# Attention and mixture-of-experts layer: FFN weight loads a step earlier, zero rows over eleven steps, first loads of routing within attention

## What was changed

- The raw rows of unit k are loaded in the step before the one in which they were loaded (`AHEAD` 1 instead of 0), so two steps ahead of their transposes; the first unit now belongs to step 16 instead of 8, the last to step 56.
- The zero rows are written three blocks a step in steps 4 to 14, one block ahead of the transpose of the second half of the heads and two behind it.
- The loads of the first tokens and of the late down weights are issued by attention: the tokens in the last step of the last sequence but one, the down weights in two halves in the last two steps.
- For that, `raw` and `p_parts` lie in `x1`, the first and second tile of routing's tokens, and `wo_hi`, `wq_hi`, `wkv_hi`, `wq_lo`, `wkv_lo` lie in `xt`. The experts' ring `x_in` also moves into `x1`. No arithmetic changes.

```diff
@@ attention
-        p_parts = sb("p_parts", [P, KVS, 2, G, P], fp16)
-        raw = sb("raw", [P, DEEP, 2 * D], fp32)
...
-        FIRST_FILL, LAST_FILL = 2 * STEPS, -(-(2 * STEPS + len(units)) // STEPS) * STEPS
+        FIRST_FILL = 4 * STEPS
+        LAST_FILL = -(-(FIRST_FILL + len(units)) // STEPS) * STEPS
...
-            AHEAD = 0
+            AHEAD = 1
+            FIRST_CLEAR, CLEARS = STEPS, 3
 
-            def clear_spare(part):
+            def clear_spare(k, n):
 
-                if part == 0:
+                if k == 0:
                     sp.wait_ge(s_raw_clear, 1)
-                n = len(spare_rows) // STEPS
-                for rows in spare_rows[part * n:(part + 1) * n if part < STEPS - 1 else None]:
+                for rows in spare_rows[k:k + n]:
                     sp.dma_start(rows, raw[:, 0, 0:D].bitcast(fp16)).then_inc(s_spare, 16)
+
+            def load_tokens():
+
+                sp.wait_ge(s_stored, 16 * (n_seq - 2))
+                sp.wait_ge(s_raw_t, len(units))
+                where, source, landed = early_loads[0]
+                sp.dma_start(where, source).then_inc(landed, 16)
+
+            def load_downs(k):
+
+                if k == 1:
+                    sp.wait_ge(s_proj, per_step(n_seq - 1, STEPS, TT, 0))
+                where, source, landed = early_loads[k]
+                sp.dma_start(where, source).then_inc(landed, 16)
...
                     turn_probs(b, p)
-                    if 1 <= b * STEPS + p <= STEPS:
-                        clear_spare(b * STEPS + p - 1)
+                    cleared = (b * STEPS + p - FIRST_CLEAR) * CLEARS
+                    if 0 <= cleared < len(spare_rows):
+                        clear_spare(cleared, 1)
                     if is_step(b, p + 1):
                         turn_heads(b, p + 1, 1)
+                    if 0 <= cleared < len(spare_rows):
+                        clear_spare(cleared + 1, CLEARS - 1)
...
                         load_weights(fill_of(b, p + AHEAD))
                     if p == 0 and b:
                         load_residual(b)
+                    if p == STEPS - 1 and b == n_seq - 2:
+                        load_tokens()
+                    if p >= STEPS - 2 and b == n_seq - 1:
+                        load_downs(p - (STEPS - 2) + 1)
@@ moe_blocks
+        room = xt[:].rearrange("p g s c n -> p (g s c n)")
+        raw = x1[:, 0].rearrange("p t d -> p (t d)").rearrange("p (a n) -> p a n", a=2)
+        p_parts = x1[:, 1].rearrange("p t d -> p (t d)").bitcast(fp16).rearrange("p (j s g n) -> p j s g n", j=2, s=2, n=P)
...
+        early_loads = [(x1[:, 0], x1_rows[:, 0:GT], s_x1[0])]
...
@@ routing, SyncE
-                load(0)
-                for i in range(0, LATE_DOWNS, 4):
-                    part = down[ATTENTION_DOWNS + i:ATTENTION_DOWNS + i + 4].rearrange("e (t p) i -> p (e t) i", p=P)
-                    sp.dma_start(raw[:, i:i + 4].rearrange("p e t i -> p (e t) i"), part).then_inc(s_raw[i // 4], 16)
                 load(1)
                 load(2)
```

More of the change, by code:

```diff
@@ L14, in attention @@
 def attention(nc, x, w_q, w_kv, w_o, rope, x1_dram, x1_moments, n_seq, ident32, ident16, units, stages, spare,
-              spare_rows):
+              spare_rows, room, raw, p_parts, s_raw_t, early_loads):
     fp32, fp16, bf16 = mybir.dt.float32, mybir.dt.float16, mybir.dt.bfloat16
@@ L71, in attention @@
         wo_stage = wo_stage.rearrange("p (k d) -> p k d", d=D)
-        wq_hi, wq_lo = sb("wq_hi", [P, DB, HQ * DH], fp16), sb("wq_lo", [P, DB, HQ * DH], fp16)
-        wkv_hi, wkv_lo = sb("wkv_hi", [P, DB, 2 * HK * DH], fp16), sb("wkv_lo", [P, DB, 2 * HK * DH], fp16)
-        wo_hi, wo_lo = sb("wo_hi", [P, KT, D], fp16), sb("wo_lo", [P, KT, D], fp16)
+        wo_hi = room[:, 0:sizes[2]].rearrange("p (k d) -> p k d", d=D)
+        first, halves = sizes[2], []
+        for n in sizes[:2] * 2:
+            halves.append(room[:, first:first + n].rearrange("p (c n) -> p c n", c=DB))
+            first += n
+        wq_hi, wkv_hi, wq_lo, wkv_lo = halves
+        wo_lo = sb("wo_lo", [P, KT, D], fp16)
         table = sb("table", [P, TT, 2, DH], fp32)
@@ L127, in attention @@
         s_raw, s_raw_clear, s_spare = [sem(f"s_raw{i}") for i in range(DEEP)], sem("s_raw_clear"), sem("s_spare")
-        s_raw_t, s_raw_hi, s_raw_lo = sem("s_raw_t"), sem("s_raw_hi"), sem("s_raw_lo")
+        s_raw_hi, s_raw_lo = sem("s_raw_hi"), sem("s_raw_lo")
         s_xn, s_xn_hi, s_xn_lo = sem("s_xn"), sem("s_xn_hi"), sem("s_xn_lo")
@@ L1003, in moe_blocks @@
         late_downs = dn_all[:, ATTENTION_DOWNS:].rearrange("p e s n -> p (e s n)").bitcast(fp32)
-        attention(nc, *ATTENTION["operands"], ident32, ident16, units, stages, late_downs, spare_rows)
+        x1_rows = x1_dram.rearrange("b (t p) d -> p (b t) d", p=P)
+        x1 = kept("x1", [P, 2, GT, D], fp32)
+        xt = kept("xt", [P, GROUPS, 2, DB, N], fp16)
+        room = xt[:].rearrange("p g s c n -> p (g s c n)")
+        raw = x1[:, 0].rearrange("p t d -> p (t d)").rearrange("p (a n) -> p a n", a=2)
+        p_parts = x1[:, 1].rearrange("p t d -> p (t d)").bitcast(fp16).rearrange("p (j s g n) -> p j s g n", j=2, s=2, n=P)
+        LATE_DOWNS = E - ATTENTION_DOWNS
+        down_raw = xt[:, GROUPS - 3:].rearrange("p g s c n -> p (g s c n)").bitcast(fp32)[:, 0:LATE_DOWNS * DB * I]            .rearrange("p (e t i) -> p e t i", e=LATE_DOWNS, t=DB)
+        s_x1 = [keep.enter_context(nc.semaphore(f"r_x1_{i}")) for i in range(2)]
+        s_down_raw = [keep.enter_context(nc.semaphore(f"r_raw{i}")) for i in range(2)]
+        s_turned_in = keep.enter_context(nc.semaphore("s_raw_t"))
+        early_loads = [(x1[:, 0], x1_rows[:, 0:GT], s_x1[0])]
+        for i in range(2):
+            first, n = i * (LATE_DOWNS // 2), LATE_DOWNS // 2
+            early_loads.append((down_raw[:, first:first + n].rearrange("p e t i -> p (e t) i"),
+                                down[ATTENTION_DOWNS + first:ATTENTION_DOWNS + first + n].rearrange("e (t p) i -> p (e t) i", p=P),
+                                s_down_raw[i]))
+        attention(nc, *ATTENTION["operands"], ident32, ident16, units, stages, late_downs, spare_rows, room, raw, p_parts,
+                  s_turned_in, early_loads)
         places = kept("places", [P, TILES * TOPK], fp32)
@@ L1020, in moe_blocks @@
         slot_rows = kept("slot_rows", [1, SLOT_TILES], i32)
-        xt = kept("xt", [P, GROUPS, 2, DB, N], fp16)
         base_early = kept("base_early", [P, EARLY, GT, D], fp32)
@@ L1073, in high_hidden @@
             return act.activation(h_hi[0:n, k], h[0:n, m % 2], ACT.Copy)
-        x1_rows = x1_dram.rearrange("b (t p) d -> p (b t) d", p=P)
         out_rows = out.rearrange("b (t p) d -> p (b t) d", p=P)
@@ L1089, in moe_blocks @@
             DEEP = 3
[L1090 to L1093, removed]
             choices = sb("choices", [P, TILES * TOPK], fp32)
@@ L1123, in moe_blocks @@
             downs = [pb("downs0"), pb("downs1")]
-            s_residual, s_x1, s_rough = sem("r_residual"), [sem("r_x1_0"), sem("r_x1_1")], sem("r_rough")
+            s_residual, s_rough = sem("r_residual"), sem("r_rough")
             s_rstd, s_xn, s_rows_hi, s_rows = sem("r_rstd"), sem("r_xn"), sem("r_rows_hi"), sem("r_rows")
@@ L1134, in moe_blocks @@
             s_passed = sem("r_passed")
-            s_const, s_raw = sem("r_const"), [sem("r_raw0"), sem("r_raw1")]
+            s_const = sem("r_const")
             s_raw_t, s_raw_hi, s_raw_lo = sem("r_raw_t"), sem("r_raw_hi"), sem("r_raw_lo")
@@ L1555, in turn_down @@
                     if i % 4 == 0:
-                        pe.wait_ge(s_raw[i // 4], 16)
+                        pe.wait_ge(s_down_raw[i // 4], 16)
                     if i >= 4:
@@ L1561, in turn_down @@
                             last = pe.transpose(raw_banks[i % 4][0:HB, b * D + t * P:b * D + (t + 1) * P],
-                                                raw[:, i, t, b * HB:(b + 1) * HB], ident32[:])
+                                                down_raw[:, i, t, b * HB:(b + 1) * HB], ident32[:])
                     last.then_inc(s_raw_t, 1)
@@ L1623, in moe_blocks @@
             base_late = sb("base_late", [P, LATE, GT, D], fp32)
-            x_in = sb("e_x_in", [P, RING, 2 * D], fp16)
+            x_in = x1[:, 0].rearrange("p t d -> p (t d)").bitcast(fp16).rearrange("p (r n) -> p r n", r=RING)
             ext = sb("e_xt", [P, 2, 2, DB, P], fp16)
```

## The program it belongs to

```python
x = x + attn(layernorm(x), Wq, Wkv, Wo)
y = layernorm(x)
probs = softmax(y @ gate_w.T); w, idx = top_k(probs, 4); w = w / w.sum(-1)
shared = (silu_mul(y @ shared_gate_up.T) @ shared_down.T) * sigmoid(y @ shared_gate_vec.T)
sparse = sum over experts e of (silu_mul(y @ expert_gate_up[e].T) @ expert_down[e].T) * combine[:, e]
x = x + shared + sparse
```

## Where the time went without the edit

| | |
|---|---|
| time, median of 3 | 1773.15 us (1770.48 to 1775.17) |
| profiled execution | 1766.5 us, span 1764.7 us |
| busy share PE, DVE, ACT, POOL | 89%, 68%, 73%, 64% |
| mean granted clock of TensorE | 0.954 |
| attention, routing's first load | last store of attention at 1103.69 us, first load of routing at 1106.25 us |
| TensorE's waits for raw FFN weights in attention | 10, of 3.6 to 4.3 us, 38.2 us in all |
| issue of eight stores of zero rows | 4.26 to 5.42 us in each of steps 1 to 4 |
| four steps with a load each, from 275.52 us | 67.0 us |
| four steps without a load, from 878.14 us | 60.9 us |
| TensorE's wait for the late down weights, from the start of routing | 10.51 us, until 1113.45 us |

### One profiled run, no edit

The page is one execution under the profiler, slowest core; times in us unless marked ns, Lnnn a source line. Parts: engine busy times, 40 slices in busy tenths (PEclk is TensorE's granted clock), DMA queues, the critical chain, the costliest instruction groups (busy, mean ns, idle before and its releaser), DMA issues. The chain is left out here.

```text
span 1764.7 us, 40867 instructions
## 1 busy us (share of the span) xinstructions
PE 1568.5 (89%) x12354; PEld 1065.1 (60%) x12355; DVE 1207.1 (68%) x2736; ACT 1296.6 (73%) x4435; POOL 1125.3 (64%) x1197
## 2 busy tenths in 40 slices
PE   4878999999999999998999997578796999999995
PEld 2555665666766666665666665344454777777753
DVE  5656877877877877877887875566564444457756
ACT  4778988988988988988999997444433666666641
POOL 4767977877877877887888985266660000056546
PEclk8989999999999999999999999899998999999998
DMA  7455555555555556656556553533333333368733
GB/s 173 95 120 127 102 106 104 108 103 114 107 111 114 108 108 120 106 107 123 96 99 110 108 97 69 177 110 115 136 134 101 124 123 121 122 188 235 226 111 117
DMA packets 460871, 215.15 MB, mean 122 GB/s; under 512 B 363313, under 2 KB 451266, under 8 KB 460738
## 3 DMA queue, kind: packets, MB, share of 16 engines
q1 hardware_dynamic: 448450, 179.84, 44.9%
q0 software_dynamic: 12288, 33.57, 6.3%
HBM read 70.73 MB, written 54.53 MB: 71 GB/s over the span
## 5 line engine op out<-in xcount | busy, mean ns | idle before, releaser
L360 POOL TENSOR_TENSOR probs<-probs,inverse 128x512 f32<-128x512 f32 x384 | 439.2, 1157 | 65.8 <-DVE inverse L650 65.8
L474 ACT ACTIVATE probs<-scores,bias 128x128 f32<-128x128 f32 (+1 forms) x1024 | 419.5, 418 | 12.5
L644 DVE TENSOR_REDUCE negmax<-scores 128x2 f32<-128x512 f32 (+1 forms) x384 | 258.0, 681 | 155.3 <-PE scores L812 154.3
L1664 POOL DMA_INDIRECT xt<-expert_results,placeu_all x128 | 124.7, 974 | 303.7 <-DMA expert_results<-e_y 258.2
L341 POOL TENSOR_TENSOR rotated<-products 128x320 f32<-128x320 f32 x256 | 221.4, 886 | 58.7 <-DVE products L623 58.7
L812 PE MATMUL scores<-heads_t 128*128 128x128 f16 (+1 forms) x2048 | 239.4, 251 | 0.0
L348 POOL TENSOR_TENSOR stacked<-rotated,stacked 128x640 f16<-128x640 f32 x128 | 180.0, 1406 | 92.2 <-ACT stacked L459 92.1
L623 DVE TENSOR_TENSOR products<-proj,table 128x640 f32<-128x640 f32 x256 | 198.1, 814 | 46.9 <-PE proj L792 46.7
L791 PE MATMUL proj<-wq_hi,xn_t 128*128 128x512 f16 x512 | 190.4, 385 | 19.2 <-DVE wkv_lo L612 13.9
L474 ACT ACTIVATION_READ_ACCUMULATOR probs<-scores,bias 128x1 f32 x1024 | 204.0, 199 | 0.0
L877 PE MATMUL heads_out<-wo_hi,dn_all 128*128 128x256 f16 x1024 | 188.3, 273 | 3.5 <-DVE dn_all L661 3.5
(11 more groups left out here) (216 smaller groups left out, 3330.4 us busy)
## 6 DMA issues: line engine op xcount, KB each, us to landing
e_x_in<-token_rows SPq DMA_DIRECT2D x160, 128.0 KB
expert_results<-e_y SPq DMA_DIRECT2D x160, 128.0 KB
raw<-_ffn_expert_gate_up_dram SPq DMA_DIRECT2D x22, 256.0 KB, 3.3
x_in<-in_L_attn_x_dram SPq DMA_DIRECT2D x16, 256.0 KB, 3.4
x_res<-in_L_attn_x_dram SPq DMA_DIRECT2D x16, 256.0 KB, 3.1
token_rows<-raw SPq DMA_DIRECT2D x32, 128.0 KB, 1.9
x_scratch<-x_out SPq DMA_DIRECT2D x16, 256.0 KB, 2.4
x<-x_scratch SPq DMA_DIRECT2D x8, 512.0 KB, 4.0
```

The lines of the kernel that those rows point to most:

```text
L360: pool.tensor_tensor(pr, pr, inverse[:, u, 0:heads].unsqueeze(2).broadcast_to([P, heads, keys]), ALU.mult).then_inc(s_norm, 1)
L474: last = act.activation(probs[:, u, h * keys:(h + 1) * keys], scores[u % 3][:, h * keys:(h + 1) * keys], ACT.Exp, bias=bias[:, u, h:h + 1] ...
L644: dve.tensor_reduce(negmax[:, u, 0:heads], scores[u % 3][:, :].rearrange("p (h k) -> p h k", k=keys), AX.X, ALU.max, negate=True).then_inc ...
```

## Expected

Attention's step length was taken as the distance between two transposes of probabilities, issued one after another by SyncE's queue. Gains of 47 + 14 + 4 = 65 us gave 1708 us, range 1696 to 1726 us.

## Timing with the edit

Run time went down by 4.4%.

The changed kernel takes 1693.55 us (median of 4 runs, 1691.52 to 1695.88) against 1771.82 us for the kernel before beside it: 0.9559 of its time, 95% interval 0.9534 to 0.9584, 78 us less. The profiled executions differ by 74.7 us (span 1690.0 against 1764.7 us); single executions of either kernel lie 4 to 7 us apart, so the last few microseconds are not to be divided up. The mean granted clock rose from 0.954 to 0.972.

A forecast was written before the change was run, and what follows sets the result against it.

The forecast's parts named there:

- about 1 us kept in each of ten steps: Attention steps with a load: transposes and splits of raw rows stay and keep about 1 us, leaving 4.7 us gained per step.
- 9 us for the zero rows: Attention: one store of three still ahead of the heads' transpose in eleven steps, at about 0.8 us each, costs 9 us.
- The step with a load: Second step of a sequence in attention: TensorE's wait for raw FFN rows goes, 4.7 us from each of ten steps, 47 us.
- The lower bound of the forecast, 38 us: Attention: at least TensorE's ten waits for raw rows, near 4 us each and 38.2 us in all, are gained.
- The zero rows: Attention steps 1 to 4: zero-row stores ahead of the heads' transpose cost part of 25 us; spreading them gains 14 us.
- The start of routing: Start of routing: with first tokens and down weights loaded before, the first split of down weights starts about 4 us earlier.
- The way to no gain: Attention: eleven zero-row steps each stretched about 6 us, 68 instead of 25 us, ending at 1774 us; chance of slower 0.03.

## Looking back

### Why the prediction had the direction right and the size too small

The forecast was 1708 us, 65 us less than before; the kernel took 1693.6 us, 78 us less, below the range of 1696 to 1726 us by 2.4 us. The two causes that the forecast named held: a wait of TensorE for raw rows, and stores of zero rows ahead of a transpose. Two charges against the gain were too large: about 1 us kept in each of ten steps, where nothing was found, and 9 us for the zero rows that still stand ahead of a transpose, where 2 to 3 us were found. The lower clock behind a wait stands in no step of the forecast; it came into the sum only because step lengths were taken from the trace.

**Main cause.** In ten steps of attention TensorE stood idle for 3.4 to 4.3 us until raw FFN rows had landed that were loaded only in the step before, and behind nine of these ten waits it ran at its lower clock. Loading the rows one step earlier, and nothing else, took the kernel before from 1773.9 to 1722.1 us; taking that alone out of the changed kernel gave 1749.0 us. Leaving the load of the kernel before where it was and letting TensorE transpose the rows later in the step gave 1723.2 us, so it was the wait and the clock behind it, not the load's place among the transfers. The second cause is the order in SyncE's queue in steps 1 to 4, where eight stores of zero rows were issued ahead of a transpose that the next scores wait for: with all of them moved behind that transpose the kernel before took 1746.9 us, and these steps 63.7 instead of 85.6 us.

**The step with a load: 47 us forecast, 52.2 us found.** The wait went as forecast. The forecast took the length of one such step from the trace, 20.9 us against 15.1 us without a load, and kept about 1 us of the difference for transposing and splitting the rows. That 1 us is the first mis-sized term: the step takes 15.06 us with a load and 15.05 us without. Without a unit ScalarE is busy for 14.87 and TensorE for 13.73 of 15.10 us (the kernel before, from 878.1 us), with one for 14.87 and 14.48 us (the kernel that transposes the rows later), so a unit's transposes, 0.6 us, find room in TensorE's idle time. A smaller error the other way hid part of it: the ten steps took 20.3 us on average, not 20.9. Without the 1 us the forecast would have come to 58 us, so that 47 came as near as it did was partly luck.

The lower bound of the forecast, 38 us, counted idle time only; the other 14 us of the 52.2 are, by difference, slower work. One wait of 3.76 us cost 6.0 us: behind it the granted clock was 0.50 and eight matmuls took 3.68 instead of 1.94 us. The page "TensorE: Matmul & The Clock Gate" of the Trainium skill (section "What's actually happening") has the engine's clock gated by how busy it has been, at 1.2 or 2.4 GHz; the windows agree, 0.50 behind this wait and 1.00 in the changed kernel's step without one, and the doubled duration fits the two levels.

**The zero rows: 14 us forecast, about 20 us found** (the gain of attention outside those ten steps). The cause held; the charge for what is left ahead of the transpose did not, and it is the second mis-sized term. The forecast divided the 25 us that steps 1 to 4 were too long by 32 stores and charged those 0.8 us for one store in each of eleven steps, 9 us in all. With all stores behind the transpose steps 1 to 4 fell by 22.0 us; with the stores spread over eleven steps attention gained 20.0 us outside the steps with a load, so the spreading cost about 2 us. In steps 4 to 8 the changed kernel takes 78.4 us, and the kernel with all stores behind, which has stores only in the first of them, takes 75.6 us: 0.6 us a step. In steps 9 to 14 no cost shows: 92.7 us, against 93.6 us in the kernel with only the loads earlier, which has no stores there but the work of a unit in each step. One reason is in the traces: steps 1 to 4 had lost 7.9 of their 21 us to slower matmuls (granted clock 0.86) around idle times of up to 4.6 us, and where a single store stands ahead, in steps 4 to 14, the granted clock is 1.00. The rest of the price was not taken apart. The forecast had also set aside about 2 us of the 25 for the splitting of output weights; 2.8 us stayed with all stores behind (63.7 against 60.9 us), so that allowance was about right.

**The start of routing: 4 us forecast, 4.2 us found.** The first tokens and late down weights were there, and VectorE's wait of 3.4 us for the tokens went. Counted from the first load that routing issues, the first product of the router begins after 10.4 instead of 14.5 us, so the gain lies ahead of it. The forecast's 4 us were meant for the first splitting of down weights; counted likewise, their transposes begin about 7 us earlier, so that the number came out is partly luck. This rests on the traces alone; the early loads were not run by themselves.

**The way to no gain** that the forecast named supposed that each of the eleven steps with zero rows would be stretched by about 6 us, as far as a step with eight stores had been. The first five lost about 0.6 us each, and the others showed no loss.

By the traces the sum is 52.2 + 20.0 + 4.2 - 1.8 (experts, slightly longer), which is the 74.7 us but for rounding. The 3.6 us between that and the medians are not assigned; single executions differ by as much.

### What to carry to other kernels

Price a wait of TensorE by the length of the step that holds it against the same step without it, not by the idle time alone, since the work behind it may run at half the clock: here it did behind nine of ten waits. In a queue that issues everything in order, put bulk stores behind the transposes that the next step needs, into time in which the queue would wait anyway; here how many there were mattered less than what they stood ahead of. A wait for a load can go as well by moving its use later (1723.2 us here) as by moving the load earlier (1722.1 us), if the engine has other work to put in between.

### What the runs showed of the hardware that was not expected

The traffic of the stores cost nothing that shows: with eight stores of 128 KB in each of steps 1 to 4, issued within 4.3 to 6.0 us behind the transpose, these steps took 14.7 to 17.3 us, and the first three of them were within 0.01 us of the same steps of the changed kernel, which have no such store. The same stores ahead of the transpose made steps of 20.4 to 22.4 us.

Waits of nearly one length had different prices. One of 3.49 us (until 222.34 us) left eight matmuls at 3.55 us and a step of 19.7 us; one of 3.41 us (until 757.11 us) left them at 1.94 us, with a granted clock of 1.00, and a step of 18.5 us. What made the difference is open.
